# Three feed-forward input products moved into the last cross-attention batch, with an early place for half of their weights

**Profiler page.** One profiled execution on the slowest core, in us unless ns is written; L12 is line 12 of the kernel. 1 busy time (PEld: TensorE's weight loads), 2 busy tenths in 40 slices (PEclk: granted clock), 3 DMA queues, 4 the chain that ended last, 5 costly groups with the idle time before them and its releaser, 6 DMA issues.

```text
span 953.4 us, 22072 instructions
## 1 busy us (share of the span) xinstructions
PE 888.0 (93%) x7712; PEld 825.7 (87%) x7712; DVE 757.1 (79%) x1650; ACT 672.7 (71%) x2009; POOL 393.6 (41%) x506
## 2 busy tenths in 40 slices
PE   7999997999999999999987899899999976999998
PEld 6788787798989889898977798799899976899998
DVE  5887779788889898989887888788888886476664
ACT  6677658778788877878876877678878876233433
POOL 1215535335444344444354554555666654110010
PEclk9999998899999999999999999999999999899999
DMA  8231002144111111212151223323323213110100
GB/s 234 78 118 37 12 29 63 29 77 87 35 36 37 39 42 28 51 24 46 24 112 45 51 56 64 69 50 73 75 48 50 58 39 81 34 32 27 33 23 23
DMA packets 85748, 51.72 MB, mean 54 GB/s; under 512 B 43272, under 2 KB 79112, under 8 KB 85640
## 3 DMA queue, kind: packets, MB, share of 16 engines
q1 hardware_dynamic: 85640, 50.32, 21.6%
HBM read 41.64 MB, written 8.65 MB: 53 GB/s over the span
## 4 chain that ended last, share of the span: by engine, by line
PE 61%; ACT 13%; DVE 10%; DMA 6%; issue 5%; POOL 2%; SPq 2%; DVEq 0%; POOLq 0%; ACTq 0%
PE bank L1487 10%; PE bank L1488 8%; PE bank L1489 8%; PE bank L1732 5%; ACT p L842 5%; PE bank L1784 4%; PE bank L1785 3%; PE bank L1504 3%; DMA rsumT<-rsums_dram 3%; PE bank L1752 3%; PE bank L1803 2%; DMA rsums_dram<-rsum 2%; PE bank L1805 2%; PE bank L1804 2%; PE bank L1608 2%
## 5 line engine op out<-in xcount | busy, mean ns | idle before, releaser
L842 ACT ACTIVATE p<-bank,negmax 128x256 f32<-128x256 f32 (+1 forms) x512 | 208.0, 427 | 16.7 <-DVE negmax L1249 13.1
L630 POOL TENSOR_TENSOR oT_scaled<-oT,rsumT 128x256 f32<-128x256 f32 x128 | 97.7, 763 | 295.0 <-DMA rsumT<-rsums_dram 154.7
L1487 PE MATMUL bank<-hT_hi,w_hi 128*128 128x256 f32 x640 | 189.9, 297 | 8.8 <-DVE qkT_lo L1317 3.5
L1488 PE MATMUL bank<-hT_lo,w_hi 128*128 128x256 f32 x640 | 179.4, 280 | 0.0
L1489 PE MATMUL bank<-hT_hi,w_lo 128*128 128x256 f32 x640 | 179.3, 280 | 0.0
L1487 PEld LDWEIGHTS bank<-hT_hi,w_hi 128*128 128x128 f32 x640 | 121.5, 190 | 16.7 <-issue 10.3
L1489 PEld LDWEIGHTS bank<-hT_hi,w_lo 128*128 128x128 f32 x640 | 122.0, 191 | 0.0
L1488 PEld LDWEIGHTS bank<-hT_lo,w_hi 128*128 128x128 f32 x640 | 121.9, 190 | 0.0
L1784 PE MATMUL bank<-pT_hi,v_hi_lo 128*128 128x256 f32 (+1 forms) x384 | 102.0, 293 | 16.0 <-DVE oT L1285 11.6
L842 ACT ACTIVATION_READ_ACCUMULATOR p<-bank,negmax 128x1 f32 x512 | 109.8, 214 | 0.0
L852 ACT CAST pT_hi<-bank 128x512 fp32r<-128x512 f32 x128 | 68.9, 591 | 53.5 <-PE bank L1752 53.4
(11 more groups left out here) (204 smaller groups left out, 2689.4 us busy)
## 6 DMA issues: line engine op xcount, KB each, us to landing
rsumT<-rsums_dram SPq DMA_DIRECT2D x256, 64.0 KB, 3.3
w_stage<-in_weights SPq DMA_DIRECT2D x47, 256.0 KB, 5.2
x_in<-x_dram SPq DMA_DIRECT2D x24, 256.0 KB, 4.4
x_dram<-x_out SPq DMA_DIRECT2D x16, 256.0 KB, 4.1
l_x<-in_x SPq DMA_DIRECT2D x4, 512.0 KB, 5.0
x_dram<-l_out SPq DMA_DIRECT2D x4, 512.0 KB, 2.8
rsums_dram<-rsum SPq DMA_DIRECT2D x128, 2.0 KB, 3.8
out_dram<-x_out SPq DMA_DIRECT2D x8, 256.0 KB, 2.1
```

Source lines behind the costliest of these rows:

```text
L630: nc.gpsimd.tensor_tensor(on[:, :].rearrange("p (t q) -> p t q", t=NT), of[:, G % DEEP, :].rearrange("p (t q) -> p t q", t=NT), rT[:, G % ...
L842: last = nc.scalar.activation(p[:, G % 2, e, t * cols:(t + 1) * cols], scores_at(G, e, t), ACT.Exp, bias=negmax[:, G % 2, t, e:e + 1], acc ...
L1487: nc.tensor.matmul(dst, lh, rh, start=(i == 0), stop=False)
L1488: nc.tensor.matmul(dst, lh, rl, start=False, stop=False)
```

**Starting point.**

- time, median of 3: 951.3 us (951.27 to 952.26)
- profiled execution: its time, its span: 955.47 us, 953.4 us
- busy over the span: PE, DVE, ACT, POOL: 93%, 79%, 67%, 41%
- cross batches, 710 to 740 us: PE, DVE, ACT busy: 29.20, 25.72, 24.88 us of 30
- sums to DRAM and back, median from issue to landing: 3.8 us, 3.3 us
- last sums: reciprocal on VectorE: 797.01 us
- product with the last oT_lo (L1803) starts: 811.43 us
- wait of PE for a context (L1710), 470 to 775 us: 1.5 us in 2 waits

**Task.**

```python
def attention(x, ctx, Wq, Wk, Wv, Wo, bo):          # 16 heads of 64
    q, k, v = split(x @ Wq), split(ctx @ Wk), split(ctx @ Wv)
    attn = softmax(einsum('bihd,bjhd->bhij', q, k) * 64 ** -0.5)
    return einsum('bhij,bjhd->bihd', attn, v).reshape(b, n, 1024) @ Wo + bo
h = layernorm(x, ln1_g, ln1_b)
x = attention(h, h, a1_Wq, a1_Wk, a1_Wv, a1_Wo, a1_bo) + x
h = layernorm(x, ln2_g, ln2_b)
x = attention(h, context, a2_Wq, a2_Wk, a2_Wv, a2_Wo, a2_bo) + x
h = layernorm(x, ln3_g, ln3_b)
u, gate = split(h @ ff_Wp + ff_bp, 2, axis=-1)      # 256 -> 2 x 1024
return u * gelu(gate, approximate=False) @ ff_Wo + ff_bo + x
```

**Change tried.**

- Units 20 and 21, one half of the feed-forward's input weights, get another home: the half of the value tile, and of the transposed probabilities, that cross-attention does not use. They are split at the end of cross batches 10 and 11.
- The units 20 to 25 are loaded at step 0 of cross batches 9 to 14, where 24 and 25 were loaded in steps 6 and 7 of batch 15. In batch 15 units 22 to 24 are split in steps 2 to 6, high and low part in different steps; unit 25 is split in step 7 (high) and after the feed-forward's fourth input product (low).
- Input products `up(0, 0)` to `up(0, 2)` run in steps 5 to 7 of batch 15, with the gate of the first two in steps 6 and 7. The first feed-forward batch then runs its other five, and all output products `down` behind them.
- `project_out` of batch 15 is spread over steps 4 to 7, and contexts are loaded at step 0 instead of 5.

```diff
--- before.py
+++ after.py
@@ -90,6 +90,9 @@
     + [columns(A2W + "v", 0), columns(A2W + "k", 0), columns(A2W + "q", 0), columns(A2W + "k", 1),
        columns(A2W + "q", 1), columns(A2W + "v", 1), whole(2, 6, 2048), whole(2, 7, 3072)] \
     + [whole(3, c, 4096 + c * CH) for c in range(4)] + [whole(3, 4, 0), whole(3, 5, 1024)]
+
+UP0 = 20
+EARLY = 3
 
 Phase = namedtuple("Phase", "n cols gamma beta bias wo")
 A1 = Phase(1, S, "L1_xattn_ln1_g", "L1_xattn_ln1_b", "L1_xattn_a1_bo", "L1_xattn_a1_Wo")
@@ -250,8 +253,8 @@
             kdh = qkh[:, :, 1, 0:2 * SC]
             kdl = qkl[:, :, 1, 0:2 * SC]
 
-            gl = p[:, 0, 0, :].rearrange("p (a n) -> p a n", a=2)
-            fu = p[:, 0, 1, :].rearrange("p (a n) -> p a n", a=2)
+            gl = p[:, :, 0, S:2 * S]
+            fu = p[:, :, 1, S:2 * S]
             fh = qkh[:, :, 0, :]
             fl = qkl[:, :, 0, :]
 
@@ -294,6 +297,12 @@
 
         def wcols(name, kt, lo_col, n):
 
+            if name == "L1_xattn_ff_Wp" and kt == 0 and lo_col < FF:
+                return vv[:, 1, lo_col:lo_col + n], vv[:, 1, CH + lo_col:CH + lo_col + n]
+            if name == "L1_xattn_ff_Wp" and kt == 0:
+                part, col = divmod(lo_col - FF, S)
+                at = (slice(None), part // 2, part % 2, slice(S + col, S + col + n))
+                return pTh[at], pTl[at]
             a = AT[name] + kt * NCOL[name] + lo_col
             return WH[:, a:a + n], WL[:, a:a + n]
 
@@ -311,13 +320,22 @@
                         sp.dma_start(dst, src).then_inc(done, 16)
 
         def unit_of(buf, n):
+
+            if n == UP0:
+                at = 0 if buf is WH else CH
+                return vv[:, 1, at:at + CH].rearrange("p (a n) -> p a n", a=2)
+            if n == UP0 + 1:
+                return (pTh if buf is WH else pTl)[:, :, :, S:2 * S].rearrange("p g e n -> p (g e) n")
             u = UNITS[n]
             part = buf[:, u.at:u.at + u.width].rearrange("p (a n) -> p a n", a=2)
             return part[:, :, u.half * HALF:(u.half + 1) * HALF]
 
+        def staged_unit(n):
+            return stage[:, n % STAGES, :].rearrange("p (a n) -> p a n", a=4 if n == UP0 + 1 else 2)
+
         def weights_hi(act, n):
             act.wait_ge(staged[n % STAGES], staged_until(n))
-            src, dst = stage[:, n % STAGES, :].rearrange("p (a n) -> p a n", a=2), unit_of(WH, n)
+            src, dst = staged_unit(n), unit_of(WH, n)
             if UNITS[n].scaled:
                 nc.scalar.mul(dst, src, DH ** -0.5).then_inc(w_hi_ready, 1)
             else:
@@ -326,7 +344,7 @@
         def weights_lo(dve, n):
             dve.wait_ge(staged[n % STAGES], staged_until(n))
             dve.wait_ge(w_hi_ready, n + 1)
-            src, dst, hi = stage[:, n % STAGES, :].rearrange("p (a n) -> p a n", a=2), unit_of(WL, n), unit_of(WH, n).bitcast(F32)
+            src, dst, hi = staged_unit(n), unit_of(WL, n), unit_of(WH, n).bitcast(F32)
             if UNITS[n].scaled:
                 nc.vector.scalar_tensor_tensor(out=dst, in0=src, scalar=DH ** -0.5, in1=hi,
                                                op0=ALU.mult, op1=ALU.subtract).then_inc(w_ready, 1)
@@ -396,6 +414,11 @@
         def score_bank(G, e):
 
             return bank[(2 * G + e) % 3 if G < STEPS // 2 else G % 2]
+
+        def up_bank(it, j):
+            if it == 0 and j <= EARLY:
+                return bank[(3, 0, 1, 4)[j]]
+            return bank[j % 4]
 
         def o_bank(G):
 
@@ -533,16 +556,14 @@
                     store(b - 1)
                 if i == 4:
                     load(b + 2)
-                if i == 5 and B < b + 2 < 2 * B:
+                if i == 0 and B < b + 2 < 2 * B:
                     load_context(b + 2)
                 if b == 1 and i < 4:
                     load_weights(sp, 12 + i, 13 + i)
                 if b == B - 1 and 2 <= i < 6:
                     load_weights(sp, 14 + i, 15 + i)
-                if B + 1 <= b < B + 5 and i == 2:
-                    load_weights(sp, 19 + b - B, 20 + b - B)
-                if b == 2 * B - 1 and i >= 6:
-                    load_weights(sp, 18 + i, 19 + i)
+                if B + 1 <= b < B + 7 and i == 0:
+                    load_weights(sp, UP0 - 1 + b - B, UP0 + b - B)
             spread_sums(STEPS - 1)
             store(2 * B - 1)
             for b in range(2 * B, 3 * B):
@@ -926,6 +947,8 @@
                     round_values(b + 1, 0)
                 copy_low_values(G - 1)
                 round_pT(G)
+                if not more and i == 7:
+                    round_f(0, 0)
                 if G + 1 < STEPS:
                     softmax_pair(G + 1)
                 if i == 3 and b == B:
@@ -943,24 +966,32 @@
                 if b == B and i in (3, 4):
                     act.wait_ge(y["wo"], B)
                     weights_hi(act, 15 + i)
-                if not more and i >= 3:
-                    weights_hi(act, 17 + i)
+                if b in (B + 2, B + 3) and i == 7:
+                    weights_hi(act, UP0 + b - B - 2)
+                if not more and i in (2, 3, 5):
+                    weights_hi(act, (0, 0, UP0 + 2, UP0 + 3, 0, UP0 + 4)[i])
+                if not more and i >= 6:
+                    gate(0, i - 6)
+                if not more and i == 7:
+                    weights_hi(act, UP0 + 5)
                 if i == 7 and b + 2 < 2 * B:
                     round_context(b + 2)
 
+            def gate(it, j):
+                act.wait_ge(y["up"], it * 8 + j + 1)
+                if 8 * it + j >= 2:
+                    act.wait_ge(y["glu"], it * 8 + j - 1)
+                nc.scalar.activation(gl[:, j % 2, :], up_bank(it, j)[:, S:2 * S], ACT.Gelu,
+                                     bias=pp[:, NPC - 8 + j:NPC - 7 + j]).then_inc(y["gelu"], 1)
+
             def feed_forward(b):
                 it = b - 2 * B
-                for j in range(FF // 128):
-                    act.wait_ge(y["up"], it * 8 + j + 1)
-                    if 8 * it + j >= 2:
-                        act.wait_ge(y["glu"], it * 8 + j - 1)
-                    nc.scalar.activation(gl[:, j % 2, :], bank[j % 4][:, S:2 * S], ACT.Gelu,
-                                         bias=pp[:, NPC - 8 + j:NPC - 7 + j]).then_inc(y["gelu"], 1)
+                for j in range(EARLY - 1 if it == 0 else 0, FF // 128):
+                    gate(it, j)
+                    if it == 0 and j == EARLY - 1:
+                        copy_low_values(STEPS - 1)
                     if j >= 1:
                         round_f(it, j - 1)
-                    if j == 1 and it == 0:
-                        copy_low_values(STEPS - 1)
-                        weights_hi(act, 25)
                 round_f(it, FF // 128 - 1)
                 if b + 1 < 3 * B:
                     prepare(b + 1)
@@ -1403,10 +1434,24 @@
                     queries_low(b + 1, i - 5)
                 if b == B and i in (3, 4):
                     weights_lo(dve, 15 + i)
-                if not more and i >= 3:
-                    weights_lo(dve, 17 + i)
+                if not more and i == 7:
+                    f_low(0, 0)
+                if b in (B + 2, B + 3) and i == 7:
+                    weights_lo(dve, UP0 + b - B - 2)
+                if not more and i in (3, 4, 6):
+                    weights_lo(dve, (0, 0, 0, UP0 + 2, UP0 + 3, 0, UP0 + 4)[i])
+                if not more and i >= 6:
+                    gated(0, i - 6)
                 if i == 7 and b + 2 < 2 * B:
                     context_low(b + 2)
+
+            def gated(it, j):
+                dve.wait_ge(y["gelu"], it * 8 + j + 1)
+                if 8 * it + j >= 2:
+                    dve.wait_ge(y["f_lo"], it * 8 + j - 1)
+                nc.vector.scalar_tensor_tensor(out=fu[:, j % 2, :], in0=up_bank(it, j)[:, 0:S],
+                                               scalar=pp[:, NPC - 16 + j:NPC - 15 + j], in1=gl[:, j % 2, :],
+                                               op0=ALU.add, op1=ALU.mult).then_inc(y["glu"], 1)
 
             def f_low(it, j):
                 dve.wait_ge(y["f_hi"], it * 8 + j + 1)
@@ -1415,19 +1460,15 @@
 
             def feed_forward(b):
                 it = b - 2 * B
-                for j in range(FF // 128):
-                    dve.wait_ge(y["gelu"], it * 8 + j + 1)
-                    if 8 * it + j >= 2:
-                        dve.wait_ge(y["f_lo"], it * 8 + j - 1)
-                    nc.vector.scalar_tensor_tensor(out=fu[:, j % 2, :], in0=bank[j % 4][:, 0:S],
-                                                   scalar=pp[:, NPC - 16 + j:NPC - 15 + j], in1=gl[:, j % 2, :],
-                                                   op0=ALU.add, op1=ALU.mult).then_inc(y["glu"], 1)
+                for j in range(EARLY - 1 if it == 0 else 0, FF // 128):
+                    gated(it, j)
+                    if it == 0 and j == EARLY - 1:
+                        add_low_values(STEPS - 1)
                     if j >= 1:
                         f_low(it, j - 1)
```

(71 more changed lines are left out.)

**Estimate beforehand.** Not TensorE but the ScalarE and VectorE loop (4.41 us a step), then the last sums, set the last cross batch's time. 951.3 - 10.2 - 0.5 + 2.0 = 942.6, taken as 943.3 us, range 939.5 to 947.5.

**After the run.** New time over old: 0.9952, so close to no change.

The kernel after took 944.08 us (median of 20 runs), the kernel before 947.68 us beside it: ratio 0.9952, 95% interval 0.9936 to 0.9969, about 4.5 us faster by the ratio and 3.6 us by the two medians. The 20 of the kernel before hold the three of the table before; without them their median is 946.64 us. Two more comparisons gave 0.996 (0.994 to 0.998) and 0.995 (0.9928 to 0.9971). The ratios leave out executions far above the rest: one of the kernel after at 2949.89 us, in the third comparison, and two of 25 of the kernel before at 963.2 us, in the first four experiments. The forecast was 8.0 us faster, to 943.3 us. So the direction was right and the time lies in the range, but by the ratio the gain is little more than half of the forecast.

What follows compares the result with a forecast made beforehand.

Steps and rivals of the forecast that it cites:

- an earlier last reciprocal of the softmax sums: Steps 4 to 7 of the last cross batch: two splits leave, high and low parts stop waiting; 1.5 us earlier.
- shorter transfers of those sums with the GpSimd operation behind them: After the last reciprocal: with no weight load beside them, two DMA trips and GpSimd take some 3.5 us less.
- three input products of the feed-forward moved ahead of the last scaled output: Behind the last oT_lo: three of four input products, 1.4 us each, move ahead into gaps, so 4.2 us go.
- 1 us of clock: End of the last cross batch: about 1 us saved of the stretch at clock 0.75.
- the price of two splits in full batches: Batches 10 and 11, TensorE nearly full, VectorE busy 86%: 1.2 us each at most, some 2 us lost.
- Earlier contexts: Batches ahead of the last: contexts loaded earlier may give 0.5 us.
- The other side: Trips keep their length, products and gate delay sums 3 us, splits cost batches 10 and 11 5 us: near 954 us; slower 0.03.

Runs made afterwards that it cites:

- the third comparison: The kernel after, unchanged, against the kernel before on a third chip, where before took 945.39 us: ratio 0.995 (0.9928 to 0.9971).
- the first four experiments: On one chip against before (956.45 us): homes alone 1.0054, gate's place alone 0.9984, loads alone 0.9933, after with early products put back 0.9931.

**Why the prediction was right in direction and too large in size.**

**Main cause.** The change took 11.4 us out of the tail, the stretch from the start of the last cross batch to the end of the second feed-forward batch. It gave back 7.2 us in the six batches before it, where two of the weight splits now stand, and about 0.3 us in each later feed-forward batch, half of whose input weights now lie elsewhere. These three numbers come from single traces of both kernels on one chip; in two more executions of the kernel after the six batches took 205.66 and 203.18 us instead of 205.34, so the giving back is 5.0 to 7.5 us against the 198.15 us of before. Timed there, the change gave a ratio of 0.995 (0.9928 to 0.9971), and at first 0.9952 (0.9936 to 0.9969), some 4.5 us. A forecast of 8.0 us had only 2.0 us of this giving back.

**The tail: near the forecast, with one term too small.** The forecast had 10.2 us there: an earlier last reciprocal of the softmax sums (1.5 us), shorter transfers of those sums with the GpSimd operation behind them (3.5 us), three input products of the feed-forward moved ahead of the last scaled output (4.2 us), and 1 us of clock. The tail shrank by 11.7 us in the first two traces and by 11.4 us on the other chip. Of this the reciprocal came 1.4 us earlier in its batch (1.3 us on the other chip), and from it to the last projection took 10.36 us instead of 14.42, so 4.1 us less (10.45 instead of 12.94, so 2.5 us less). Behind the last projection it was 6.2 us less (7.6 us on the other chip). There TensorE has 209 matmuls instead of 246, three products fewer, which is near 4.3 us at the 0.117 us that one takes, as forecast. The clock is the term that was too small: it was granted at 0.91 over these 32.17 us (0.87 over 33.53 us on the other chip), and at 1.00 in the kernel after. An estimate from these rows is 3 to 4 us for it, where the forecast had 1 us. That the clock stays up is not sure either: over a whole tail of the kernel after it was 1.00 in two executions and 0.98 in a third.

**The place in the batch was worth less than the order.** With the three products put back behind the batch, and all else kept, the tail took 70.71 us, against 68.66, 69.94 and 68.52 us in three executions with them in the batch. So their place there is worth 0.8 to 2.2 us, by traces alone. Put back, they fill the gap ahead of the last scaled output, and behind the last projection the matmuls are as few (211) and the time nearly the same, 26.41 us against 25.94. In the batch, they bring the first gate, with its table load of 1.28 us, in front of the last reciprocal. Over 9 us of the tail's gain are there with the products put back. They belong to the order behind the batch, the two splits less in it, the high part no longer waited for, the weight loads gone from it, and the clock. Beyond the estimates above, how they divide among these was not tried.

**The step that failed most: the price of two splits in full batches.** The forecast put 2.0 us on them, from their lengths. They cost two waits of TensorE, 1.46 and 1.22 us, because each stood ahead of the rounding of the next context, with the low part waiting for the high one. Behind the waits the granted clock fell to half, and the six cross batches ahead of the last took 205.34 us against 198.15 us. The earlier loads are not the reason: the kernel before with them alone took 198.31 us there. With the context rounded ahead of the split, on another chip, the waits moved to the next query products (1.34 and 1.33 us) and the clock stayed up in the profiled execution; the same batches took 201.45 us, still 3.3 us above 198.15. So some 3 us are the waits and what goes with them, in either order tried, and up to 4 us more the clock, when it falls. With that order the kernel took 938.65 us and the kernel after 941.4 us on the same chip, but their intervals overlap, so the better order is likely, not shown. No run took the two splits out of these batches with the rest of the change kept.

The Trainium skill says under "HAM oscillation — how this bites in real kernels" in TensorE: Matmul & The Clock Gate that waits of TensorE between bursts, there for transfers, let its clock fall, so that the next burst starts at the lower rate. The trace agrees, with a wait for VectorE: 0.54 us busy in the 2 us around it, and 0.50 of full clock over 4 us that begin 2 us later.

Such a cost is not fixed: of eight waits of 1.2 to 1.5 us in four executions with the splits in this order, five were followed by half clock, and neither of the two of 1.34 and 1.33 us in the other order was.

**The step that was missing: the price of the new homes.** The forecast took every input product at 1.4 us, wherever its weights lie. With only the homes of half of the input weights changed, and no order, the kernel was slower by a ratio of 1.0054 (1.0025 to 1.0083), and five feed-forward batches took 17.91 us each against 17.55 with only the gate's buffers moved. Over five traces with the old homes it was 17.55 to 17.65 us, over six with the new ones 17.91 or 17.92 us. The median matmul of the first term had 276 or 281 ns with weights in the old tile, and 283 or 286 ns with weights in the new ones. Over eight batches an estimate from the batches is 2 to 3 us, at the low end of the timed 2.4 to 7.9 us. Why the new homes are slower stays open.

In TensorE: Matmul & The Clock Gate, under "Step-by-step: what each phase is for", the Trainium skill says: "Loading the next tile's weights doesn't steal SBUF read bandwidth from the running matmul." By that rule the place of the weights would not reach the matmul that runs while they are loaded. Here, with the new homes, both are longer: the matmuls with weights there by 2 to 10 ns in the median, and the loads with 190 to 192 ns instead of 188. No run tells the two apart, so the rule is neither borne out nor refuted; that a batch is 0.3 us longer is measured.

**Earlier contexts: 0.5 us forecast, 0 or 6 measured.** The trace of before had two waits for contexts (1.5 us) and three for scaled outputs in the third and fifth cross batch (4.1 us); the forecast used only the first kind, at a third. With only the contexts and four weight units asked for sooner, a chip where the kernel before takes 956.45 us gained a ratio of 0.9933 (0.9907 to 0.996), and one where it takes 945.39 us gained nothing, 0.999 (0.9972 to 1.0008). On the second the transfers landed sooner (a median of 3.2 us for the sums against 3.9), and neither wait was there. These waits are also why the first traces of before and after lay 11.3 us apart: the one of before had them and took 207.16 us in the six cross batches ahead of the last, 9 us more than the second trace of that kernel.

**The other side.** The way to a slower kernel had the trips unchanged and the sums 3 us late. The trips got shorter and the reciprocal earlier. Its other half, 5 us and more for the splits, came true: the six batches that hold them took 5.0 to 7.5 us more. Against 11 us from the tail that did not turn the sign. That the time still lies near the forecast is in part luck: the clock in the tail gave more than its term, and the splits and the homes took back more than they were given.

**What to carry to other kernels.**

Work moved out of an idle tail into full batches costs more than its length when it stands ahead of something that TensorE needs next: look for the consumer behind it in that engine's order, and count the clock that may fall behind the wait. Filling a gap with work is worth only what the same work would not have filled one gap later: three products put back from the batch into the next gap cost 0.8 to 2.2 us of tail, where their length is 4.2 us. A wait on a transfer in one trace may be absent on another chip (5.6 us of waits on one, none on the other), so a gain from earlier loads has to be read from more than one profile.

**What was not expected of the hardware.**

- With half of the input weights in two other tiles, a feed-forward batch took 17.91 us instead of 17.55, with the same instructions in the same order. The median 128x256 matmul with weights in the new tiles took 283 or 286 ns at full clock, in the old one 276 or 281 ns.
- A wait of TensorE of 1.46 us was followed by 10 us in which the clock was below full on average (0.88, 0.50 and 0.70 in three stretches of 2, 4 and 4 us), while a wait of 1.34 us at nearly the same place in another execution was followed by none.
- The same kernel took 956.45 us on one chip and 945.39 us on another. By one trace on each, 9.3 us of it lay in the six cross batches ahead of the last (207.49 us, with only the gate's buffers moved, against 198.15), where the transfers of the sums (2 KB) had a median of 3.9 us to landing on the one and 3.2 us on the other.
